# Reordering the boundary between projections and attention, and spreading the first batch's loads and reciprocals

### Which function is being tuned?

```python
xq, xk, xv = (x @ w.T for w in (wq, wk, wv))     # 32 heads of 16
xq, xk = rotary_pos_emb(xq), rotary_pos_emb(xk)
scores = where(causal, einsum('bqhd,bkhd->bhqk', xq, xk) * 16 ** -0.5, -1e30)
attn = einsum('bhqk,bkhd->bqhd', softmax(scores), xv) @ wo.T
x = layernorm(x + attn)
nx = x * rsqrt(mean(x * x) + 1e-5) * ln_w
ffn = einsum('bsi,hi->bsh', silu(nx @ gate_w.T) * (nx @ up_w.T), down_w)
out = layernorm(x + ffn)
```

### Which lines change?

At the boundary, the value tile of each 128 tokens is projected one group later than before; the last one goes into bank `o_ps`, in two halves among the scores of step two, and its copy and the last rotary cast stand among ScalarE's first exponentials. All maxima of the first two pairs end one group earlier, pair one's are joined, turned and placed before step two, and the last rotary sums stand behind step two's first maximum. The memory layout puts what the late tile reads outside the probabilities. The gate and up weights are loaded in steps 4 to 11 instead of 2, 3 and 28 to 30. For the first batch, the reciprocals of the sums are made in four parts behind steps 21 to 24 instead of at once before 21; the loads of reciprocals and attention tiles come one pair per step in 26 to 29 instead of in 22 and 26, the residual loads in 21 and 22 instead of 27, and the scaling in GpSimd's steps 27 to 30 instead of 24 to 27.

```diff
+SUMS_STEP, SUM_PARTS = EARLY + 1, 4
-LEAD = {NBLK - 2: ("", "bcd", "bcd", "abcd"), NBLK - 1: ("abcd", "abcd", "abcd", "ab")}
+LEAD = {NBLK - 2: ("", "abcd", "abcd", "abcd"), NBLK - 1: ("abcd", "abcd", "abcd", "")}
...
 # SyncE
-                    if tb == NBLK - 1 and g == 1:
-                        place_maxima(0, 0)
+                    if tb == NBLK - 1 and g in (1, 3):
+                        place_maxima(g // 2, g // 2)
...
-                if not isinstance(t, int) or t >= LEAD_STEPS:
+                if not isinstance(t, int) or t > LEAD_STEPS:
                     place_maxima(t - 1, j - 1)
...
-            for t in range(LEAD_STEPS, SLOTS):
+            for t in range(LEAD_STEPS, 3 * SLOTS):
+                if t == SLOTS:
+                    all_stored(NBLK)
                 step(t, t)
-                for k in range((t - LEAD_STEPS) * 2, (t - LEAD_STEPS) * 2 + 2):
-                    sp.dma_start(gate_sb[:, k, :], by_tile(gateT)[:, k, :]).then_inc(ffn_w_in, 16)
-            all_stored(NBLK)
-            with sp.Fori(1, EARLY // SLOTS) as i:
+                if t >= SLOTS:
+                    k, to, src = t % SLOTS, *((gate_sb, gateT) if t < 2 * SLOTS else (up_sb, upT))
+                    sp.dma_start(to[:, k, :], by_tile(src)[:, k, :]).then_inc(ffn_w_in, 16)
+            with sp.Fori(3, EARLY // SLOTS) as i:
...
-                sp.wait_ge(recip_done, b_ + 1)
+                sp.wait_ge(recip_done, (b_ + 1) * SUM_PARTS)
...
-                if t == EARLY + 1:
+                if t in (EARLY + 1, EARLY + 2):
+                    load_res(t - EARLY - 1)
+                if t == SUMS_STEP + SUM_PARTS:
                     spread_recip(0)
-                if t == EARLY + 2:
-                    load_recip(0, range(2))
-                    load_attn(0)
-                if t == EARLY + 6:
-                    load_recip(0, range(2, KT))
-                if t == EARLY + 7:
-                    load_res(0)
-                    load_res(1)
-                if t >= STEPS - SLOTS:
-                    for k in (((0, 1), (2,), (3,))[t + SLOTS - STEPS]):
-                        sp.dma_start(up_sb[:, k, :], by_tile(upT)[:, k, :]).then_inc(ffn_w_in, 16)
+                if t > SUMS_STEP + SUM_PARTS and t - SUMS_STEP - SUM_PARTS <= KT:
+                    k = t - SUMS_STEP - SUM_PARTS - 1
+                    load_recip(0, (k,))
+                    load_attn(0, (k,))
...
 # GpSimd
-            rotated_lo(1, 0)
+            rotated_lo(1, 0, range(3))
             negated(0, 0)
-            rotated_lo(1, 1)
+            rotated_lo(1, 0, (3,))
...
+            pool.wait_ge(v_free, 2 + NBLK // 2 * ST)
+            values_of(0, 0)
+            rotated_lo(1, 1, range(2))
+            negated(1, 1)
+            rotated_lo(1, 1, range(2, 4))
             pool.wait_ge(v_free, 2 + NBLK * ST)
+            values_of(1, 1)
...
-                if EARLY + 4 <= t < EARLY + 4 + KT:
-                    first_outputs(t - EARLY - 4)
+                if 2 <= t - SUMS_STEP - SUM_PARTS < 2 + KT:
+                    first_outputs(t - SUMS_STEP - SUM_PARTS - 2)
...
 # ScalarE
                 for g in range(4):
-                    v_out(tb, g)
-                    rotated_hi(tb, g)
+                    if (tb, g) != (NBLK - 2, 0):
+                        rotated_hi(tb - (g == 0), (g - 1) % 4)
+                        v_out(tb - (g == 0), (g - 1) % 4)
...
             def step(t, j):
-                exps(t, range(0, COPY_AT))
-                if not (isinstance(t, int) and t == 0):
+                if isinstance(t, int) and t == 0:
+                    exps(t, range(0, 2))
+                    rotated_hi(NBLK - 1, 3)
+                    exps(t, range(2, 4))
+                    v_out(NBLK - 1, ST - 1, o_ps)
+                    exps(t, range(4, UNITS))
+                else:
+                    exps(t, range(0, COPY_AT))
                     output(t, j)
-                exps(t, range(COPY_AT, UNITS))
+                    exps(t, range(COPY_AT, UNITS))
...
 # VectorE
-                if e == 1 and t >= 1:
+                if e == 1 and t >= 1 and t != LEAD_STEPS:
                     join(t - 1)
-                if e == TURN_AT and t >= 1:
+                if e == TURN_AT and t >= 1 and t != LEAD_STEPS:
                     turned(t - 1)
...
                     lead(places[places.count("a"):])
+                    if led[0] == LEAD_STEPS * EVENTS and places:
+                        join(LEAD_STEPS - 1)
                     behind = tb, g
             rotary_terms(*behind)
-            rotary_sums(*behind)
+            turned(LEAD_STEPS - 1)
...
                 for e in range(EVENTS):
                     maxima(t, e)
+                    if t == LEAD_STEPS and e == 0:
+                        rotary_sums(*behind)
...
-                if t == EARLY + 1:
-                    sum_recips(0)
                 step(t)
+                if 0 <= t - SUMS_STEP < SUM_PARTS:
+                    sum_recips(0, t - SUMS_STEP)
...
 # TensorE
                         if t == LEAD_STEPS and own == 0:
-                            pe.wait_ge(v_free, 2 + NBLK * ST)
+                            pe.wait_ge(v_free, 2 + NBLK * ST - 1)
                         if t == LEAD_STEPS and own == 1:
                             pe.wait_ge(max_taken, LEAD_STEPS * EVENTS)
                         st_scores_of(before, before, own)
+                        if t == LEAD_STEPS and own < 2:
+                            project_v(NBLK // 2 - 1, 1, ST - 1, range(own * 2, own * 2 + 2), o_ps)
...
-                        project_v(n, j, g, range(half * 2, half * 2 + 2))
+                        if (tb, g) != (NBLK - 2, 0):
+                            project_v(n, j if g else 0, (g - 1) % 4, range(half * 2, half * 2 + 2))
```

More of the change, by code:

```diff
@@ L190, in layer_kernel @@
         x_raw = [a(f"x_raw{j}", [P, KT, BLK]) for j in range(2)]
-        w_hi = [a(f"w_hi{n}", [P, KT, DIM], F32R) for n in range(3)]
-        w_lo = [a(f"w_lo{n}", [P, KT, DIM], F32R) for n in range(3)]
-        OWN_AT = a.at
+        x_hi, x_lo, w_hi, w_lo = ([None] * n for n in (2, 2, 3, 3))
+        x_hi[1] = a("x_hi1", [P, KT, BLK], F32R)
+        x_lo[1] = a("x_lo1", [P, KT, BLK], F32R)
+        for n in (1, 2):
+            w_hi[n] = a(f"w_hi{n}", [P, KT, DIM], F32R)
+            w_lo[n] = a(f"w_lo{n}", [P, KT, DIM], F32R)
         term = [a(f"term{n}", [P, BLK]) for n in range(4)]
@@ L196, in layer_kernel @@
         sin_sb = a("sin_sb", [P, SEQ])
-        OWN_END = a.at
-        x_hi = [a(f"x_hi{j}", [P, KT, BLK], F32R) for j in range(2)]
-        x_lo = [a(f"x_lo{j}", [P, KT, BLK], F32R) for j in range(2)]
+        x_hi[0] = a("x_hi0", [P, KT, BLK], F32R)
+        x_lo[0] = a("x_lo0", [P, KT, BLK], F32R)
+        w_hi[0] = a("w_hi0", [P, KT, DIM], F32R)
+        w_lo[0] = a("w_lo0", [P, KT, DIM], F32R)
         ROT_AT = a.at
@@ L496, in spread_recip, with load_attn @@
             def spread_recip(b_):
-                sp.wait_ge(recip_done, b_ + 1)
+                sp.wait_ge(recip_done, (b_ + 1) * SUM_PARTS)
                 sp.dma_start(r_dram[b_].rearrange("h (c n) -> (h c) n", n=SUMS), sums).then_inc(recip_stored, 16)
-                sp.wait_ge(recip_stored, 16 * (b_ + 1))
             def place(n):
                 return n * BLK // SEQ, slice(n * BLK % SEQ, n * BLK % SEQ + BLK)
-            def load_attn(n):
+            def load_attn(n, ks=range(KT)):
                 if n:
@@ L511, in load_attn @@
                 b_, cols = place(n)
-                for k in range(KT):
+                for k in ks:
                     to = attn[:, k, :] if n else attn_first[:, k, :]
@@ L517, in load_recip @@
                 b_, cols = place(n)
+                sp.wait_ge(recip_stored, 16 * (b_ + 1))
                 for k in ks:
@@ L559, in _ @@
             spread_recip(1)
+            sp.wait_ge(recip_stored, 16 * BATCH)
             for n in range(NBLK):
@@ L598, in stack_constants, with rotated_lo @@
                         nc.gpsimd.memset(plain(k_st[s][rows, :]), 1.0).then_inc(stack_const, 1)
-            def rotated_lo(n, j):
-                for g in range(4):
+            def rotated_lo(n, j, groups=range(4)):
+                for g in groups:
                     use = n * 8 + j * 4 + g
@@ L677, in _ @@
             pool.wait_ge(small_made, MASKS_MADE + 2)
+            pool.wait_ge(v_free, 2 + NBLK // 2 * ST)
[3 more added lines that the diff above has]
+            rotated_lo(1, 1, range(2, 4))
             pool.wait_ge(v_free, 2 + NBLK * ST)
+            values_of(1, 1)
             def step(t, j):
-                if not (isinstance(t, int) and t == 0):
-                    negated(t, j)
+                negated(t, j)
                 values_of(t, j)
-            for t in range(SLOTS):
+            for t in range(LEAD_STEPS, SLOTS):
                 step(t, t)
@@ L783, in _, with v_out @@
             nc.scalar.copy(w_hi[2][:], w_raw[2][:]).then_inc(w_hi_done, 1)
-            def v_out(tb, s):
```

(27 more changed lines are left out.)

### What does the profiler show before the change?

One profiled execution on the slowest core, in us unless ns is written; L12 is line 12 of the kernel. 1 busy time (PEld: TensorE's weight loads), 2 busy tenths in 40 slices (PEclk: granted clock), 3 DMA queues, 4 the chain that ended last, 5 costly groups with the idle time before them and its releaser, 6 DMA issues.

```text
span 1128.0 us, 22679 instructions
## 1 busy us (share of the span) xinstructions
PE 1095.3 (97%) x8224; PEld 752.1 (67%) x8224; DVE 775.6 (69%) x1861; ACT 512.0 (45%) x917; POOL 130.4 (12%) x231
## 2 busy tenths in 40 slices
PE   7999989999999999999999999999999999999996
PEld 5787654555555545445555888878888788878885
DVE  6566777999999999679972565556565665556344
ACT  5131136777777777567756331323223232322220
POOL 2441230000000002123001001000010001000001
PEclk9999997999999999679999999999999999999999
DMA  7786665633344444336714200002001110001000
GB/s 244 240 261 168 169 210 151 139 78 78 78 86 92 89 111 106 91 68 171 188 41 150 75 19 1 28 29 94 0 1 57 38 56 1 1 1 38 0 0 37
DMA packets 60311, 98.21 MB, mean 87 GB/s; under 512 B 9536, under 2 KB 26432, under 8 KB 60224
## 3 DMA queue, kind: packets, MB, share of 16 engines
q1 hardware_dynamic: 60224, 97.02, 32.3%
HBM read 58.46 MB, written 38.01 MB: 86 GB/s over the span
## 4 chain that ended last, share of the span: by engine, by line
PE 88%; DVE 4%; DMA 3%; SPq 2%; ACT 1%; issue 1%; POOL 1%; POOLq 0%; ACTq 0%; DVEq 0%
PE psum L1234 51%; PE psum L1328 15%; PE psum L1282 11%; PE psum L1296 8%; PE psum L1305 2%; SPq L427 1%; PE psum L1431 1%; POOL rot_lo L607 1%; DMA k_st<-qk_parts 1%; ACT probs L819 1%; DMA qk_parts<-rot_lo 1%; DMA qk_parts<-rot_hi 1%; DVE res L1132 1%; DMA x_raw<-xT 0%; DVE x_lo L921 0%
## 5 line engine op out<-in xcount | busy, mean ns | idle before, releaser
L819 ACT ACTIVATE probs<-psum 128x512 f32<-128x512 f32 x576 | 312.8, 595 | 121.1 <-PE psum L1305 65.4
L980 DVE CUSTOM_DVE_ANT_0 psum<-psum,later 128x128 f32<-128x128 f32 (+3 forms) x512 | 238.8, 518 | 55.4 <-PE psum L1282 53.0
L1328 PE MATMUL psum<-probs,v_pair 128*32 128x256 f32 (+1 forms) x2816 | 206.4, 364 | 0.5 <-ACT o_sb L831 0.5
L1282 PE MATMUL psum<-k_st,q_st 48*128 48x512 f32 (+3 forms) x768 | 163.2, 442 | 6.2 <-DMA q_st<-m_turn 2.6
L976 DVE TENSOR_REDUCE row_max<-psum 128x2 f32<-128x1024 f32 x128 | 152.7, 1213 | 10.2 <-PE psum L1282 9.2
L1296 PE MATMUL psum<-q_st,k_st 50*128 50x512 f32 (+3 forms) x768 | 148.4, 404 | 5.6 <-ACT probs L819 5.3
L1115 DVE TENSOR_TENSOR hid<-psum,hid 128x512 f32<-128x512 f32 x56 | 38.7, 690 | 152.6 <-PE psum L1234 152.6
L1282 PEld LDWEIGHTS psum<-k_st,q_st 48*128 48x128 f32 x768 | 72.4, 192 | 101.2 <-issue 55.6
L871 ACT ACTIVATE hid<-psum 128x512 f32<-128x512 f32 x56 | 33.5, 598 | 208.0 <-PE psum L1234 190.0
L1328 PEld LDWEIGHTS psum<-probs,v_pair 128*32 128x32 f32 x2816 | 68.8, 110 | 54.9 <-issue 21.3
L1296 PEld LDWEIGHTS psum<-q_st,k_st 50*128 50x128 f32 x768 | 75.9, 194 | 39.2 <-ACT probs L819 27.6
(11 more groups left out here) (119 smaller groups left out, 1570.4 us busy)
## 6 DMA issues: line engine op xcount, KB each, us to landing
qk_parts<-rot_hi SPq DMA_DIRECT2D x32, 512.0 KB, 5.3
q_st<-qk_parts SPq DMA_DIRECT2D x64, 192.0 KB, 4.6
k_st<-qk_parts SPq DMA_DIRECT2D x64, 192.0 KB, 5.0
qk_parts<-rot_lo SPq DMA_DIRECT2D x16, 512.0 KB, 5.9
attn_raw<-o_sb SPq DMA_DIRECT2D x64, 128.0 KB, 2.5
q_st<-m_turn SPq DMA_DIRECT2D x256, 2.0 KB
recip<-sum_recip SPq DMA_DIRECT2D x16, 256.0 KB
res<-x SPq DMA_DIRECT2D x4, 1024.0 KB, 5.9
```

The source lines that it names most:

```text
L819: nc.scalar.activation(probs[:, n, :], st_ps[n % ST_RING], ACT.Exp, scale=SCALE)\
L980: ins = nc.vector.tensor_tensor_reduce(src[:, h, 0:w], src[:, h, 0:w], later[:, BLK - w:], 1.0, 2 * MASKED, ALU.add, ALU.max, own[:, c, h, ...
L1282: mm = nc.tensor.matmul(to[:, h, 0:w], q_st[s][rows, qb * P:(qb + 1) * P], k_st[s][rows, c * BLK:c * BLK + w], start=True, stop=True)
L1328: mm = nc.tensor.matmul(o_ps[rows:rows + 2 * HD, cols:cols + count * P].rearrange("r (q x) -> r q x", x=P), v_pair[j % 2][:, kb, h, :], we ...
```

### How fast was the old version?

| what | value |
|---|---|
| time, median of three runs | 1120.88 us (1112.38 to 1121.56) |
| profiled execution: its own time, its span | 1129.74 us, 1128.0 us |
| mean granted TensorE clock | 0.975 |
| TensorE busy | 1095.3 us (97% of the span) |
| VectorE busy | 775.6 us (69%) |
| ScalarE busy | 512.0 us (45%) |
| GpSimd busy | 130.4 us (12%) |
| HBM traffic | 58.46 MB read, 38.01 MB written |

### What was expected?

TensorE at half clock was taken as the limit at both places; 24 us of clock loss plus 7.0 us of holes gave 31 us at most, about 25 expected, hence 1096 us, range 1086 to 1113.

### Faster or slower?

The kernel now needs 0.54% less time.

| | before | after |
|---|---|---|
| median of 20 runs each | 1123.42 us | 1115.59 us (1109.36 to 1126.59) |
| ratio to before, 95% interval | | 0.9946 (0.9921 to 0.9972) |
| profiled execution: its own time, span, mean granted clock | 1129.74 us, 1128.0 us, 0.975 | 1126.21 us, 1124.4 us, 0.977 |

The change is faster by 0.5%, where 2.2% was forecast. The profiled execution of the change is one of its five longest. Its twenty runs stand in three groups that go by the granted clock alone: four at 0.993 to 0.994 take 1109.4 to 1109.8 us, eleven at 0.985 to 0.988 take 1114.5 to 1118.4 us, five at 0.976 to 0.977 take 1125.1 to 1126.6 us.

What follows compares the result with a forecast made beforehand.

Steps and rivals of the forecast that it cites:

- the late part's mechanism: Late attention: TensorE waits 2.6 us for maxima rows; four attention loads take 3.19 us of the issue queue ahead of them.
- so the holes should mostly close: Boundary and late part: early maxima, late value tile and rotary cast, one load pair per step remove TensorE's 2.4, 2.0, 2.6 us waits.
- the sum: Both places: 24 us lost at half clock plus 7.0 us of holes, 31 us at most, about 25 expected.
- 24 us for half clock: Boundary and late stretches: about 56 us ran at half clock, progressing at 0.57 of full speed.
- 7 us for the holes: TensorE's waits in front of the slow stretches, 2.4, 2.0 and 2.6 us, add 7.0 us.
- 31 us at most: Both places: upper limit of the gain, 24 us from half clock and 7.0 us from holes.
- the expected 25 us: Both places: gain expected of 31 us, as ScalarE and VectorE still finish a little first and the clock may dip shortly.
- The rate: Half-clock steps progress at about 0.57 of their speed: 38 to 42 matmuls in 5 us against about 70.
- 56 us at half: Whole run: clock lost is 2.5% of 1128 us, so about 56 us ran at half clock.
- The strongest way to the other side: Boundary keeps a hole; moved loads or later scaled attention tiles cause a third clock drop: 15 us more, 1136 us.

### Why was the prediction wrong?

**Main cause of the measured outcome.** The change gains only 0.5% because TensorE still falls to half clock at the boundary, although the holes in front of that fall were closed, and because it makes a new hole of 4.4 us earlier. In the profiled execution the late slow stretch of 31 us is gone, but the boundary stretch is 41 us instead of 20, and 4.4 us of idleness with 7 us at half are new. With twelve unused products added among attention's first scores the clock stayed at full speed there and four runs took 1110.3 to 1111.9 us, where twenty runs of the change, on another chip, take 1109.4 to 1126.6 us; with the first two early maxima moved later as well, four runs took 1105.1 to 1105.8 us.

**Right: the late part's mechanism.** The forecast read the late hole of 2.6 us as a queue effect: four attention loads ahead of the maxima's DMAs. With the loads issued one pair per step the hole is gone and the clock is 1.00 between 455 and 500 us. The late part put alone on the kernel before removes that stretch as well, in the one execution profiled. Its price in time is shown by the balance of the traces (about 16 us), not by the times of that kernel: a median of 1126.94 us, ratio 0.997 (0.991 to 1.003). In its profiled execution the boundary stretch lasted 48 us instead of 20 and took most of the gain back; where its other nine runs lost theirs no trace shows.

**Wrong: "so the holes should mostly close", taken to mean that the clock would hold.** They did close: between 162 and 171 us no wait of TensorE lasts over 0.5 us, where 2.4 and 2.0 us stood before. The clock fell all the same, from about 170.7 us on, and stayed at half for 41 us. In front of the fall TensorE was busy for 4.7 and 4.1 us of two windows of 5 us. Attention's first step there has no products of exponentials and values for four of its nine places, and its scores wait in turn for ScalarE and VectorE, each of which also finishes rotary work. Added products alone kept the clock up, eight runs of eight (0.994 or more), against four of twenty in the change itself, on another chip (0.993 or more), and four of ten with the early maxima moved but no products added (0.995 or more). So long waits aren't needed for the fall, and more work there prevents it. What starts it stays open: the added work also removes two of three short waits, and the number of matmuls doesn't decide, since those two windows hold 26 and 31 in the change and 25 and 28 with the products added. Nor do the busy time and the short waits decide alone: with the early maxima moved, the profiled execution has the same order, the same 4.7 and 4.1 us and three waits of 0.3 to 0.5 us, and the clock held. The Trainium skill (TensorE: Matmul & The Clock Gate, "A second HAM failure mode: psum-queue depth-cycling") tells of another kernel in which TensorE's very short idle times between groups of matmuls came often enough for the clock to swing between its two levels. The change's trace fits this in part, with three waits of 0.3 to 0.5 us and one fall behind them; the execution with the early maxima moved had three such waits and no fall.

**Missed: a new hole.** The forecast called nothing of what moved early harmful. Two moves bring TensorE to the first maximum sooner: the value tile is gone from the first group of the third projection block (twelve products, 2.7 us), and the first maximum stands one place earlier, ahead of twelve more (2.7 us). TensorE is ready for it at 86.7 us instead of 91.9 us, but the stack's DMAs are issued from 84.8 us on, no earlier than before (83.8 us); it now waits 4.4 us for the stack and loses the clock for 7 us. With the unused products in place, making those first two maxima later brought 1111.15 us down to 1105.41 us: 5.7 us, a term that the sum lacked.

**Mis-sized: the sum itself.** The sum had 24 us for half clock and 7 us for the holes. Its 31 us at most were read from an execution of 1129.74 us and taken from a median of 1120.88 us, 8.9 us less. That execution had longer half-clock stretches than a typical one, going by its mean clock of 0.975: on the chip of the experiments, the seven runs of that kernel at 1119 to 1123 us have 0.983 or 0.984. From its own time the same sum gives 1129.7 - 31 = 1098.7 us, and the expected 25 us give 1105 us, close to the 1105.4 us of the kernel with the products added and the early maxima moved later, which carries 2.7 us of unused work. The rate was right: two runs of the change with its first two early maxima moved later (1118.6 us at 0.980, 1102.9 us at 0.997) differ by 15.7 us for 0.017 x 1110 x 2 = 38 us at half, 0.42 us per us; the forecast used 0.43. The median missed the forecast by 19.6 us. An estimate of the shares, from runs on two chips: 8.9 us for the start of the sum, 5.7 us for the new hole, and 6 us for the boundary, the distance from the change's median to its four runs at 0.993 to 0.994 (1109.5 us). As the forecast had set aside 6 of its 31 us, some 5 us stay unassigned; only 51 of its 56 us at half lie at the two places (20 and 31), which is 2 of these 5. So in a typical run the start of the sum is the largest single term, and the boundary costs less than in the profiled one.

**The strongest way to the other side was half right.** It named a hole that stays at the boundary and a third dip behind a new hole, at 1136 us. The boundary's holes closed but its dip stayed, and a new hole with a dip behind it came; the forecast put that hole at the moved loads or the late attention tiles, and its 1136 us leave no gain from the late part. The late dip was really removed, so the whole stays a little faster.

### What carries over to other kernels?

Closing the holes that stand in front of a clock fall need not save the clock: look at the whole stretch, and test whether TensorE has too little to do in it by adding work that nobody reads. When a piece of work is moved away, ask what now arrives earlier, and whether its data are there. Take a loss that was read from one execution from that execution's own time, and where the runs of one kernel differ, read their clocks beside their times before trusting a median.

### What was not expected of the hardware?

- The length of a stretch at half clock varies widely. Behind the 4.4 us hole in the projections, with 128x512 products, it lasted 7 us. In attention it lasted 20 us in the kernel before and 48 us with only the late part changed, behind the same boundary code, 41 us at the boundary of the change and 31 us behind the late hole of the kernel before, with TensorE shown busy throughout, but for the first two windows of the 20 and the 48 us. Yet behind a wait of 2.2 us for a stack, also in attention, it lasted 7 us. What ends it wasn't found.
- The same kernel gives executions 17 us apart (1109.4 and 1126.6 us) that differ in the mean clock (0.994 and 0.977). The same order of instructions in attention's first step, with the same busy time and waits of 0.3 to 0.5 us, lost the clock in the profiled execution of the change and kept it in that of the change with the early maxima moved.
- With 2.7 us of products added, eight runs of eight are steady: spreads of 1.6 and 0.8 us where 17 and 18 us stood without them.
